# Attention scores of the first layer: two row tiles of 64 channels instead of 128 stacked rows

### What does this kernel compute?

```python
h = group_norm(x, gn_scale, gn_bias)
qkv = einsum('oc,bcn->bon', qkv_w, h.reshape(8, 512, 1024)) + qkv_b
q, k, v = split(qkv, 3)                       # 8 heads of 64 channels, 1024 positions
attn = softmax(einsum('bhcn,bhcm->bhnm', q / 8, k), axis=-1)
out  = einsum('bhnm,bhcm->bhcn', attn, v)
x = x + proj_w @ out + proj_b
```

### What does the change do?

Both forms of the scores are now made of products of 64 rows. Rows 0 to 63 of the new tiles hold the channels of a head for the first half of the queries (c = 0), rows 64 to 127 the same channels for the second half (c = 1); the keys are held twice. `scores` has one matmul for each step and c, of the high parts alone (before: high query with both key parts, stacked on 128 rows), and its two banks now belong to the two halves of the queries; the two halves of the keys follow one another. `scores_turned` has four matmuls of 64 rows for each c (high by high, high by low, low by high, and the shift as a product of its own, a row of ones in `one_row` against `q_sh`), where it had two for each half of the queries. In a step c alternates from matmul to matmul: ten of 64 rows, where there were six of 128 (65). DVE takes as many maxima of the same size as before. The number of bytes loaded for a head stays, in eight transfers instead of six.

```diff
@@ -72,10 +72,13 @@
-        q_hh = sb("q_hh", [P, SLOTS, N], F32R)
-        k_st = sb("k_st", [P, SLOTS, N], F32R)
-        q_lx = sb("q_lx", [P, 2, N], F32R)
-        k_hx = sb("k_hx", [P, 2, N], F32R)
+        q_hi = sb("q_hi_rows", [P, SLOTS, BANK], F32R)
+        k_hi = sb("k_hi_rows", [P, SLOTS, N], F32R)
+        q_lo = sb("q_lo_rows", [P, 2, BANK], F32R)
+        k_lo = sb("k_lo_rows", [P, 2, N], F32R)
+        q_sh = sb("q_sh", [P, 2, BANK], F32R)
+        one_row = sb("one_row", [P, P], F32R)
         v_sb = sb("v_sb", [P, KT, C])
         pt = sb("pt", [P, KT, N])
         acc = sb("acc", [P, 2, N])
...
@@ -184,14 +187,17 @@
                 def load_qk(head):
                     rows, s = slice(head * HD, (head + 1) * HD), head % SLOTS
-                    for dst, src in ((k_st[0:HD, s, :], k_dram[0]), (k_st[HD:P, s, :], k_dram[1]),
-                                     (q_hh[0:HD, s, :], q_dram[0]), (q_hh[HD:P, s, :], q_dram[0])):
-                        sp.dma_start(dst.bitcast(F32), src[rows, :]).then_inc(qk_loaded[s], 16)
-
-                def load_lx(head):
+                    for c in range(2):
+                        part, cols = slice(c * HD, (c + 1) * HD), slice(c * BANK, (c + 1) * BANK)
+                        sp.dma_start(k_hi[part, s, :].bitcast(F32), k_dram[0][rows, :]).then_inc(qk_loaded[s], 16)
+                        sp.dma_start(q_hi[part, s, :].bitcast(F32), q_dram[0][rows, cols]).then_inc(qk_loaded[s], 16)
+                def load_lo(head):
                     rows, e = slice(head * HD, (head + 1) * HD), head % 2
-                    for dst, src in ((q_lx[0:HD, e, :], q_dram[1]), (k_hx[0:HD, e, :], k_dram[0])):
-                        sp.dma_start(dst.bitcast(F32), src[rows, :]).then_inc(lx_loaded[e], 16)
+                    for c in range(2):
+                        part, cols = slice(c * HD, (c + 1) * HD), slice(c * BANK, (c + 1) * BANK)
+                        sp.dma_start(k_lo[part, e, :].bitcast(F32), k_dram[1][rows, :]).then_inc(lo_loaded[e], 16)
+                        sp.dma_start(q_lo[part, e, :].bitcast(F32), q_dram[1][rows, cols]).then_inc(lo_loaded[e], 16)
                 def move_out(b, head, count):
                     sp.wait_ge(o_done, count)
...
@@ -299,9 +305,9 @@
                 def spread_shift(b, head):
                     act.wait_ge(shift_ready, b * HEADS + head + 1)
-                    row = q_lx[HD:HD + 1, head % 2, :].bitcast(F32).rearrange("p (t q i) -> p t q i", q=4, i=32)
+                    rows = q_sh[0:P:HD, head % 2, :].bitcast(F32).rearrange("p (t q i) -> p t q i", q=4, i=32)
                     for quad in range(4):
-                        act.dma_start(row[:, :, quad, :], shift_t[quad * 32:quad * 32 + QT, :]).then_inc(shift_in[head % 2], 16)
+                        act.dma_start(rows[:, :, quad, :], shift_t[quad * 32:quad * 32 + QT, :]).then_inc(shift_in[head % 2], 16)
                 def output_hi(b, h):
                     if h >= 1:
...
@@ -440,10 +447,12 @@
                     nc.vector.tensor_scalar(xb[:, k, :], xb[:, k, :], gn[:, k:k + 1], gn[:, 32 + k:33 + k],
                                             ALU.subtract, ALU.mult).then_inc(gn_done, 1)
-                def row_max(b, h, t):
-                    for half in range(HALVES):
-                        dve.wait_ge(s_ready, b * HEADS * 2 * QT + (h * QT + t) * 2 + half + 1)
-                        nc.vector.tensor_reduce(half_max[:, t, half:half + 1], ps[:, half, :], AX_X, ALU.max, negate=True
+                def row_max(b, h, step):
+                    t, half = step // 2, step % 2
+                    for c in range(2):
+                        dve.wait_ge(s_ready, b * HEADS * 2 * QT + (h * QT + step) * 2 + c + 1)
+                        nc.vector.tensor_reduce(half_max[:, c * QT // 2 + t, half:half + 1], ps[:, c, :], AX_X, ALU.max, negate=True
                                                 ).then_inc(max_done, 1)
                 def shifts(b, h):
...
@@ -485,8 +494,12 @@
                                                    ALU.add, ALU.add).then_inc(pj_done, 1)
                 nc.vector.memset(ones[:], 1.0).then_inc(setup_done, 1)
-                nc.vector.memset(k_hx[HD:HD + 1, :, :].bitcast(F32), 1.0).then_inc(setup_done, 1)
+                nc.vector.memset(one_row[:].bitcast(F32), 0.0).then_inc(setup_done, 1)
+                nc.vector.memset(q_sh[:].bitcast(F32), 0.0).then_inc(setup_done, 1)
                 nc.vector.memset(shift[:].bitcast(F32), 0.0).then_inc(setup_done, 1)
+                dve.wait_ge(setup_done, 4)
+                for c in range(2):
+                    nc.vector.memset(one_row[c * HD:c * HD + 1, :].bitcast(F32), 1.0).then_inc(setup_done, 1)
                 for k in range(KC):
                     for half in range(HALVES):
                         norm_stats(0, k, half)
...
@@ -550,8 +563,8 @@
                 def early(b, i, place):
                     t = early_scores(i, place)
                     if t is not None:
-                        for half in range(HALVES):
-                            scores(b, 0, t, half)
+                        for c in range(2):
+                            scores(b, 0, t, c)
                 def queries_keys(b, i):
...
@@ -570,36 +583,51 @@
                                                     start=(k == 0 and n == 0), stop=(k == KC - 1 and n == 2))
                     last.then_inc(qkv_ready, 1)
-                def scores(b, h, t, half):
-
-                    s = h % SLOTS
-                    if t == 0 and half == 0:
+                def scores(b, h, step, c):
+                    s, t, half = h % SLOTS, step // 2, step % 2
+                    if step == 0 and c == 0:
                         pe.wait_ge(qk_loaded[s], b * ((HEADS + 2 - s) // SLOTS * 64) + (h // SLOTS + 1) * 64)
                         if h >= 3:
                             pe.wait_ge(inv_done, b * HEADS + h - 2)
-                    if not (h == 0 and t == 0):
-                        pe.wait_ge(max_done, b * HEADS * 2 * QT + (h * QT + t) * 2 + half - 1)
-                    nc.tensor.matmul(ps[:, half, :], q_hh[:, s, t * P:(t + 1) * P], k_st[:, s, half * BANK:(half + 1) * BANK],
+                    if not (h == 0 and step == 0):
+                        pe.wait_ge(max_done, b * HEADS * 2 * QT + (h * QT + step) * 2 + c - 1)
+                    rows = slice(c * HD, (c + 1) * HD)
+                    nc.tensor.matmul(ps[:, c, :], q_hi[rows, s, t * P:(t + 1) * P], k_hi[rows, s, half * BANK:(half + 1) * BANK],
                                      start=True, stop=True).then_inc(s_ready, 1)
-                def scores_turned(b, h, t, half):
+                def scores_turned(b, h, t, c, n):
                     s, e = h % SLOTS, h % 2
-                    if t == 0 and half == 0:
-                        pe.wait_ge(lx_loaded[e], b * 4 * 32 + (h // 2 + 1) * 32)
-                        pe.wait_ge(shift_in[e], b * 4 * 64 + (h // 2 + 1) * 64)
-                    if half == 0:
-                        if h == 0 and t < 2:
-                            pe.wait_ge(qk_lo_done, b * QK_ITEMS + (14, 16)[t])
-                        else:
-                            pe.wait_ge(exp_done, b * HEADS * KT + h * KT + t - 1)
-                    cols = slice(half * BANK, (half + 1) * BANK)
-                    out = ps[:, ST_BANK + 2 * (t % 2) + half, :]
-                    nc.tensor.matmul(out, k_st[:, s, t * P:(t + 1) * P], q_hh[:, s, cols], start=True, stop=False)
-                    last = nc.tensor.matmul(out, k_hx[0:HD + 1, e, t * P:(t + 1) * P], q_lx[0:HD + 1, e, cols],
-                                            start=False, stop=True)
-                    if half == 1:
-                        last.then_inc(st_ready, 1)
+                    rows, cols = slice(c * HD, (c + 1) * HD), slice(t * P, (t + 1) * P)
+                    keys, queries = ((k_hi[rows, s, cols], q_hi[rows, s, :]), (k_hi[rows, s, cols], q_lo[rows, e, :]),
+                                     (k_lo[rows, e, cols], q_hi[rows, s, :]), (one_row[rows, :], q_sh[rows, e, :]))[n]
+                    return nc.tensor.matmul(ps[:, ST_BANK + 2 * (t % 2) + c, :], keys, queries, start=(n == 0), stop=(n == 3))
+                def step(b, h, t, more):
+                    if more:
+                        scores(b, h + 1, t, 0)
+                    if t == 0:
+                        pe.wait_ge(lo_loaded[h % 2], b * 4 * 64 + (h // 2 + 1) * 64)
+                        pe.wait_ge(shift_in[h % 2], b * 4 * 64 + (h // 2 + 1) * 64)
+                    if h == 0 and t < 2:
+                        pe.wait_ge(qk_lo_done, b * QK_ITEMS + (14, 16)[t])
+                    else:
+                        pe.wait_ge(exp_done, b * HEADS * KT + h * KT + t - 1)
+                    scores_turned(b, h, t, 1, 0)
+                    scores_turned(b, h, t, 0, 0)
+                    scores_turned(b, h, t, 1, 1)
+                    scores_turned(b, h, t, 0, 1)
+                    if more:
```

(24 more changed lines are left out.)

### What did one profiled run look like?

One profiled execution on the slowest core, in us unless ns is written; L12 is line 12 of the kernel. 1 busy time (PEld: TensorE's weight loads), 2 busy tenths in 40 slices (PEclk: granted clock), 3 DMA queues, 4 the chain that ended last, 5 costly groups with the idle time before them and its releaser, 6 DMA issues. The chain is left out here.

```text
span 2740.2 us, 35182 instructions
## 1 busy us (share of the span) xinstructions
PE 2658.1 (97%) x11776; PEld 1881.7 (69%) x11776; DVE 1851.4 (68%) x2574; ACT 944.9 (34%) x1163; POOL 1070.7 (39%) x453
## 2 busy tenths in 40 slices
PE   6999999999999999999999999999979999999999
PEld 5665765676586567657655766676558888888887
DVE  5688479658847874885688479658865655566555
ACT  2343144225313431441343144224433432234322
POOL 0486078328805850881387078318800000000000
PEclk9999999999999999999999999999989999999999
DMA  3662544265245435532653445255342222312232
GB/s 136 176 146 70 177 126 106 85 195 136 67 154 155 118 100 169 123 93 101 192 129 87 154 131 123 85 184 132 76 159 73 77 80 80 103 61 80 65 103 77
DMA packets 141067, 321.03 MB, mean 117 GB/s; under 512 B 22544, under 2 KB 23184, under 8 KB 140944
## 3 DMA queue, kind: packets, MB, share of 16 engines
q1 hardware_dynamic: 136848, 319.18, 40.8%
q10 hardware_dynamic: 4096, 0.27, 0.1%
HBM read 178.60 MB, written 100.66 MB: 102 GB/s over the span
## 5 line engine op out<-in xcount | busy, mean ns | idle before, releaser
L267 POOL TENSOR_TENSOR acc<-acc,pt 128x1024 f32<-128x1024 f32 x384 | 912.7, 2377 | 30.1
L446 DVE TENSOR_REDUCE half_max<-ps 128x1 f32<-128x512 f32 x1024 | 700.9, 691 | 113.2 <-PE ps L582 106.5
L297 ACT ACTIVATE pt<-ps 128x1024 f32<-128x1024 f32 x512 | 522.8, 1025 | 412.0 <-PE ps L599 412.0
L267 POOL TENSOR_TENSOR acc<-pt 128x1024 f32<-128x1024 f32 x64 | 153.3, 2396 | 872.1 <-ACT pt L297 872.1
L618 PE MATMUL ps<-pt,v_sb 128*64 128x512 f32 x2048 | 451.1, 593 | 0.0
L582 PE MATMUL ps<-k_st,q_hh 128*128 128x512 f32 x1024 | 408.9, 406 | 17.9 <-DVE half_max L446 15.6
L598 PE MATMUL ps<-q_hh,k_st 128*128 128x512 f32 x1024 | 408.5, 399 | 4.3 <-ACT pt L297 4.3
L599 PE MATMUL ps<-q_lx,k_hx 65*128 65x512 f32 x1024 | 406.2, 397 | 0.0
L618 PEld LDWEIGHTS ps<-pt,v_sb 128*64 128x64 f32 x2048 | 145.7, 137 | 289.1 <-issue 267.9
L568 PE MATMUL ps<-ho,wqkv_hi 128*128 128x512 f32 x1024 | 315.6, 390 | 0.0
L582 PEld LDWEIGHTS ps<-k_st,q_hh 128*128 128x128 f32 x1024 | 191.7, 187 | 126.2 <-DVE half_max L446 39.1
(11 more groups left out here) (104 smaller groups left out, 3202.8 us busy)
## 6 DMA issues: line engine op xcount, KB each, us to landing
q_hh<-q_hi_scratch SPq DMA_DIRECT2D x128, 256.0 KB, 6.0
ho<-o_stage SPq DMA_DIRECT2D x128, 256.0 KB, 3.5
xb<-x SPq DMA_DIRECT2D x36, 512.0 KB, 7.0
x_res<-x_scratch SPq DMA_DIRECT2D x66, 256.0 KB, 2.8
q_hi_scratch<-pt SPq DMA_DIRECT2D x64, 256.0 KB, 2.1
q_lo_scratch<-pt SPq DMA_DIRECT2D x64, 256.0 KB, 2.5
k_hi_scratch<-pt SPq DMA_DIRECT2D x64, 256.0 KB, 2.3
k_lo_scratch<-pt SPq DMA_DIRECT2D x64, 256.0 KB, 2.8
```

Of the source, the lines that this page charges most:

```text
L267: nc.gpsimd.tensor_tensor(sums, pt[:, 0, :] if j == 1 else sums, pt[:, j, :], ALU.add).then_inc(acc_done, 1)
L297: nc.scalar.activation(pt[:, t, :], ps[:, bank:bank + 2, :].rearrange("p a n -> p (a n)"), ACT.Exp).then_inc(exp_done, 1)
L446: nc.vector.tensor_reduce(half_max[:, t, half:half + 1], ps[:, half, :], AX_X, ALU.max, negate=True).then_inc(max_done, 1)
```

### What were the times without the change?

| what | value |
|---|---|
| time, median of 3 runs | 2740.86 us (2737.79 to 2741.35) |
| profiled execution, its own time | 2741.97 us |
| its span in the trace | 2740.2 us |
| granted TensorE clock, mean | 0.996 |
| PE busy | 2658.1 us (97%), 11776 matmul records |
| PEld busy | 1881.7 us (69%) |
| DVE busy | 1851.4 us (68%) |
| POOL busy | 1070.7 us (39%) |
| ACT busy | 944.9 us (34%) |

### What was predicted before the run?

The prediction took DVE's gapless maxima, tied to TensorE by two score banks, to bound the steps. About 14 us gained at the heads' tails less about 5 us lost, some 9 us gained, gave 2732 us, range 2710 to 2775.

### What happened to the run time?

The edit saved 1.7% of the run time.

The kernel after takes 2694.95 us (median of 4 runs, 2693.95 to 2696.7), the kernel before beside it 2741.11 us (2737.79 to 2741.72): ratio 0.9832, 95% interval 0.9818 to 0.9847. It is 46 us faster.

What follows compares the result with a forecast made beforehand.

Steps and rivals of the forecast that it cites:

- the steps stay near 11.2 us a head: Steps of a head: two score banks tie TensorE to DVE's sixteen maxima, 0.70 us each, so the steps gain nothing.
- Five passes of about 1.16 us for ten matmuls of 64 rows: TensorE's part of a step: two 64-row matmuls run at the same time, so ten cost five passes, about 1.16 us.
- The feared partial overlap: Steps: row tiles overlap only in part, 1.55 us instead of 1.40, about 2808 us; slower by over 0.2%: 0.31.
- TensorE's saving of 0.23 us a step: Steps: TensorE's shorter part would save 1.9 us a head, but the score banks' tie to DVE lets none through.
- A tail of 0.2 to 0.3 us a head: End of a head: the sums after the steps start 0.2 to 0.3 us earlier, 56 x 0.25 = 14 us gained.
- A loss of about 5 us among the query and key matmuls: First head's scores: pairs save up to 0.2 us, but switching 128 rows to 64 and back may drain the array twice.

### Why was the prediction right or wrong?

The prediction had the direction, and the size wrong: 9 us forecast, 46 us measured.

**The step that failed: "the steps stay near 11.2 us a head", because DVE takes sixteen maxima without a gap at 0.70 us each.** The prediction saw that a score bank is written again only when its maximum has been taken, but it priced this tie as two maxima of 0.70 us, as if DVE were at its limit, and so put the gain of the steps at nothing. DVE was not at its limit: a reduction's record is 0.69 us long, so a DVE that is fed every 0.70 us shows no gap either. What the tie costs is one maximum and the score that fills its bank again, and the second part is TensorE's. In the kernel before, a score's weight load started 0.74 us after the maximum of its bank, and the next maximum 0.66 us after that, because the score started only 0.22 us after its weight load, behind a matmul that still ran: 1.40 us a step (medians over the heads). After the change it is 0.74 and 0.54 us, 1.28 us a step, since the score starts with its weight load. The shorter time stood in the trace of the kernel before, among the query and key matmuls, where the first head's scores wait for their bank. Timeline of DVE, kernel before, merged and then from narrow windows:

```profile
323.71 2.57 DVE L446 TENSOR_REDUCE half_max<-ps 128x1 f32<-128x512 f32 x4
...
323.71 0.68 DVE L446 TENSOR_REDUCE half_max<-ps 128x1 f32<-128x512 f32 x1
324.31 0.68 DVE L446 TENSOR_REDUCE half_max<-ps 128x1 f32<-128x512 f32 x1
324.98 0.69 DVE L446 TENSOR_REDUCE half_max<-ps 128x1 f32<-128x512 f32 x1
```

The second maximum starts 0.60 us after the first, which is DVE's own pace where scores lie ready; the third, on the bank of the first, 324.98 - 323.71 = 1.27 us after it. That, not 1.40, was the floor of a step.

The main cause of the measured outcome is therefore that the change cuts TensorE's work in a step from six passes to five, so that a score no longer stands behind other matmuls when its bank comes free: sixteen maxima fell from 11.19 to 10.25 us and a head from 19.25 to 18.31. It is shown by the kernel before with nothing but one of the six full matmuls of every step left out: its sixteen maxima took 10.45 us and the kernel 2680.8 us, lower even than after the change. With the right floor the steps come to (1.40 - 1.28) x 8 = 0.96 us a head, x 56 heads = 54 us; measured from the first head of an image to its last, they came to 51 us in all.

**Five passes of about 1.16 us for ten matmuls of 64 rows: right.** With each maximum taken over half the columns, a step in which TensorE was not held up took 1.16 us, in pairs 0.23 us apart. The feared partial overlap (1.55 us a step, from a price of 0.155 us a matmul that stood in no row) did not occur as long as neighbours in the program lie on different rows; with the alternation of the two halves undone, the tiles overlapped only in part, a step took 1.51 us and the kernel 2814.8 us.

**TensorE's saving of 0.23 us a step, held back by the tie to DVE: right in part.** The prediction let none of it through; 0.12 us reach the step, and the rest is lost where the first score of a step now waits for a maximum (its weight load stands idle for 0.15 to 0.16 us). Had DVE been faster, the steps would have gained little more: with maxima of half the size the kernel took 2664.4 us, 31 us less, but only half of that in the heads, because in every second step the turned products then waited for an exponential (two steps 2.54 us).

**A tail of 0.2 to 0.3 us a head, 14 us in all: wrong.** The sums waited 0.37 us for DVE before and 0.36 us after. The head lost 0.94 us, and the sixteen maxima alone account for 11.19 - 10.25 = 0.94 us.

**A loss of about 5 us among the query and key matmuls: right.** POOL's idle time ahead of the second image's first head grew from 97.47 to 98.35 us, and so it is between all images: 0.9 us seven times, 6 us. The pair saves less than the two switches of the row tiling cost: from the matmul ahead of it to the third behind it (a pair and three 128-row matmuls) it takes 1.32 us instead of 1.13, in five of the eight pairs of the second image; the other three wait for a maximum before and after.

The sum from rows is 51 us gained in the heads and 6 us lost between the images, 45 us; the medians differ by 46 us. Of the 48 us between the two profiled spans, some 3 us lie outside the heads and these gaps (0.5 us before the first head, 2.6 us after the last head began), and no run looked for their cause.

### What carries over to other kernels?

A merged row without gaps does not say that its engine is at its limit: it may be fed at just that pace. Look for the same instruction where its input lies ready, and take its distance there as the floor of the engine (here 0.61 us for a maximum, not 0.70). Where two engines share a buffer, follow the buffer round, from its use to its next use, and write down which engine has which part; the loop costs the sum of the parts (here 0.74 + 0.66 = 1.40 us a step), and a change that shortens the part of either engine shortens the loop. Then write down the other limits of a step (here, measured in the new layout, TensorE's five passes with 1.16 us and the loop of turned products and exponential with 1.27 us): a saving on the highest is worth the distance to the next one.

### What did the runs show of the hardware that was not expected?

A reduction of 128x512 has a record of 0.69 us, yet one whose input is ready starts 0.61 us after the one before it (438.16 and 438.77 us in the kernel after); the length of the record overstates its cost by some 0.08 us.

Matmuls on different row tiles need not start in the order of the program. In the kernel with the alternation undone, the products of one half of the queries stand in the program in the order high by high, high by low, low by high, shift, and then come those of the other half. In the trace a second high by high (442.45) starts ahead of the shift (442.55) that stands before it in the program. The Trainium skill, TensorE: Matmul & The Clock Gate, Part 3 (Packing small matmuls — row/col tiling), says that matmuls start and end in strict order of the program; for starts on two row tiles these records show otherwise, and the measurement decides. How far ahead one tile can run was not measured.
